# Graph attention on one core: where the sum of rows and terms is kept, and which engine scales it by a fifth

**Profiler page.** The page is one execution under the profiler, slowest core; times in us unless marked ns, Lnnn a source line. Parts: engine busy times, 40 slices in busy tenths (PEclk is TensorE's granted clock), DMA queues, the critical chain, the costliest instruction groups (busy, mean ns, idle before and its releaser), DMA issues.

```text
span 8470.1 us, 173848 instructions
## 1 busy us (share of the span) xinstructions
PE 6797.5 (80%) x43333; PEld 4403.0 (52%) x43334; DVE 5069.7 (60%) x14634; ACT 3344.0 (39%) x10389; POOL 4723.4 (56%) x5386
## 2 busy tenths in 40 slices
PE   4999999987777877788777877777767777677775
PEld 2444447984445544444444445555545555455554
DVE  5888885213122221222111238999989999889999
ACT  1000113102222211112111127778867778666675
POOL 0000000004777767777777757777657777477774
PEclk9999999998999988889788889999989999899998
DMA  1000116861333322222222223333323333233332
GB/s 47 8 23 39 47 54 268 306 226 54 86 90 90 93 67 60 60 60 63 59 60 60 60 55 93 95 93 94 87 77 93 94 93 92 70 92 92 93 94 67
DMA packets 501742, 731.49 MB, mean 86 GB/s; under 512 B 128746, under 2 KB 406594, under 8 KB 485013
## 3 DMA queue, kind: packets, MB, share of 16 engines
q1 hardware_dynamic: 350484, 414.14, 14.8%
q0 software_dynamic: 150528, 308.58, 13.7%
HBM read 597.78 MB, written 124.32 MB: 85 GB/s over the span
## 4 chain that ended last, share of the span: by engine, by line
PE 26%; issue 22%; POOL 22%; DVE 17%; DMA 8%; DVEq 2%; POOLq 2%; ACTq 1%; ACT 0%; SPq 0%
POOL rows_and_onehots L573 21%; PE ps L875 14%; DMA rows_and_onehots<-node_table,idx 8%; PE ps L906 5%; DVE ps L1525 3%; DVE w L1514 2%; PE ps L969 2%; DVE hr L1562 2%; DVE sval L1507 1%; PE ps L901 1%; DVE maxima_in_parts L1485 1%; DVE maxima_in_parts L1548 1%; DVE maxima_in_parts L1496 1%; POOLq L595 1%; DVE maxima_joined L1469 1%
## 5 line engine op out<-in xcount | busy, mean ns | idle before, releaser
L573 POOL DMA_INDIRECT rows_and_onehots<-node_table,idx x4704 | 4574.1, 972 | 1399.3 <-issue 1192.8
L1375 DVE TENSOR_TENSOR agg<-agg,ps 128x128 f32 x660 | 190.2, 288 | 2164.9 <-PE ps L857 2136.2
L708 ACT ACTIVATE w<-ps 128x512 f32<-128x512 f32 x663 | 395.9, 597 | 2444.5 <-PE ps L969 2444.5
L568 POOL COPY idx<-src_g 128x8 int32 (+1 forms) x594 | 131.8, 222 | 2196.4 <-DMA node_table<-hr 2179.2
L969 PE MATMUL ps<-rows_and_onehots,ident 128*128 x1326 | 839.9, 720 | 603.5 <-POOLq L583 602.3
L857 PEld LDWEIGHTS ps<-rows_and_onehots,w 128*128 128x128 f32 x5280 | 776.5, 217 | 451.7 <-issue 391.2
L1067 PE MATMUL ps<-w_L_gnn_We,hr 128*128 128x512 f32 x1344 | 808.6, 686 | 67.9 <-DMA w<-turned_onehots_bf 39.9
L806 ACT ACTIVATE hr<-iota_d,dloc 128x128 f32<-128x128 f32 x2724 | 860.4, 386 | 1.6 <-ACT xrb L774 0.6
L961 PE MATMUL ps<-w_L_conv_edge,ea 65*128 65x512 f32 x1326 | 810.6, 697 | 27.1 <-DMA ea<-in_ea 17.5
L857 PE MATMUL ps<-rows_and_onehots,w 128*128 128x128 f32 x5280 | 814.1, 304 | 0.0
L1078 PE MATMUL ps<-hr,rows_and_onehots 128*128 128x132 f32 (+1 forms) x5280 | 768.3, 289 | 2.1 <-DVE hr L1562 2.1
(11 more groups left out here) (236 smaller groups left out, 11194.2 us busy)
## 6 DMA issues: line engine op xcount, KB each, us to landing
w<-turned_onehots_bf SPq DMA_DIRECT2D x672, 128.0 KB
rows_and_onehots<-node_table,idx POOLq DMA_INDIRECT x4704
hr<-in_ea SPq DMA_DIRECT2D x672, 64.0 KB
w<-adjacency_turned SPq DMA_DIRECT2D x26, 1600.0 KB, 7.4
adjacency<-rows_and_onehots SPq DMA_DIRECT2D x25, 1600.0 KB, 5.2
adjacency_turned<-rows_and_onehots SPq DMA_DIRECT2D x25, 1600.0 KB, 13.1
rows_and_onehots<-adjacency_turned SPq DMA_DIRECT2D x24, 1600.0 KB, 7.6
turned_onehots_bf<-w SPq DMA_DIRECT2D x224, 128.0 KB, 1.8
```

The lines of the kernel that those rows point to most:

```text
L573: pool.indirect_dma_start(out=G[q][:, (i % CH) * D:(i % CH + 1) * D], out_offset=None, in_=table[:, :], in_offset=bass.IndirectOffsetOnAxi ...
```

**Old kernel.**

| what | value |
|---|---|
| median time | 8478.68 us |
| profiled execution, its own time | 8471.84 us |
| its span in the trace | 8470.1 us |
| PE busy | 6797.5 us (80%) |
| VectorE (DVE) busy | 5069.7 us (60%) |
| GpSimd (POOL) busy | 4723.4 us (56%) |
| ScalarE (ACT) busy | 3344.0 us (39%) |
| mean granted TensorE clock | 0.925 of full speed |

**Task.**

```python
def _gatv2(x, src, dst, ea, Wl, bl, Wr, br, We, att, b, concat):
    n = x.shape[0]
    h, c = att.shape
    xl = (x @ Wl + bl).reshape(n, h, c)
    xr = (x @ Wr + br).reshape(n, h, c)
    e = (ea @ We).reshape(-1, h, c)
    m = xl[src] + xr[dst] + e
    m = jnp.where(m > 0, m, 0.2 * m)
    s = jnp.einsum('ehc,hc->eh', m, att)
    smax = jax.ops.segment_max(s, dst, num_segments=n)
    ex = jnp.exp(s - smax[dst])
    den = jax.ops.segment_sum(ex, dst, num_segments=n)
    alpha = ex / den[dst]
    out = jax.ops.segment_sum(xl[src] * alpha[:, :, None], dst, num_segments=n)
    out = out.reshape(n, h * c) if concat else out.mean(axis=1)
    return out + b
```

**Change tried.** The sum of gathered rows and term is written back into the term's PSUM bank instead of into SBUF (`msg`). ScalarE has a new function, `fifth_of`, that reads it and writes a fifth of it to `msg` in SBUF; it stands in ScalarE's loop between the rescale of step s-1 and the exponential of step s. VectorE's rectifier becomes a tensor-tensor maximum of the two. A new semaphore "fifth" joins ScalarE's work and VectorE's. In the GIN passes several semaphores are merged into "virtual_node", "up" and "up_out", with wait values to match; the orders they impose are the same.

```diff
-        GAT = [sems(f"gat {l} edges", "projected", "summed", "leaky", "attended", "score",
+        GAT = [sems(f"gat {l} edges", "projected", "summed", "fifth", "leaky", "attended", "score",
...
                 act.wait_ge(stored, IN_TABLE[f"gat {l} edges"])
+                term = [bank(1), bank(2)]
...
-                def body(s, u, S=S, H=H, C=C, KH=CH * H, rescale=rescale):
+                def fifth_of(s, u, S=S):
+
+                    act.wait_ge(S["summed"], s + 1)
+                    act.activation(msg[u % 2], term[u % 2], ACT.Identity, scale=0.2).then_inc(S["fifth"], 1)
+
+                def body(s, u, S=S, H=H, C=C, KH=CH * H, rescale=rescale, fifth_of=fifth_of):
                     if on(s - 1):
                         rescale(s - 1, (u - 1) % RING)
+                    if on(s + 3):
+                        fifth_of(s + 3, (u + 3) % RING)
                     if on(s):
                         act.wait_ge(S["max_drop"], s + 1)
...
-                    dve.tensor_tensor(msg[u % 2], rows_of_step(u), term[u % 2],
+                    dve.tensor_tensor(term[u % 2], rows_of_step(u), term[u % 2],
                                       ALU.add).then_inc(S["summed"], 1)
...
                 def leak(s, u):
-                    dve.wait_ge(S["summed"], s + 1)
-                    dve.scalar_tensor_tensor(out=term[u % 2], in0=msg[u % 2], scalar=0.2, in1=msg[u % 2], op0=ALU.mult,
-                                             op1=ALU.max).then_inc(S["leaky"], 1)
+                    dve.wait_ge(S["fifth"], s + 1)
+                    dve.tensor_tensor(term[u % 2], term[u % 2], msg[u % 2], ALU.max).then_inc(S["leaky"], 1)
```

**Forecast.** The prediction took a loop of VectorE's rectifier and ScalarE's list to bound attention steps: 155 us for the two four-head passes plus 10 for the one-head pass, about 165 us together, giving 8645 us, range 8570 to 8720.

**Outcome.** The edit cost 2.2% of the run time.

The kernel after the change took 8667.27 us (median of 8 runs, 8663.98 to 8670.88), beside 8478.6 us for the kernel before (8 runs, 8472.84 to 8484.66). The ratio is 1.0221, 95% interval 1.021 to 1.0233: slower by 188.7 us. The profiled execution took 8667.06 us and has a span of 8665.3 us.

The account below looks back on a forecast made before the run.

Parts of the forecast that it names:

- The loop, forecast at 5.12 us: Attention passes with four heads: rectifier to exponentials 0.80, through rescale 3.68, new scaling 0.60 us; a step takes about 5.12 us.
- What a step costs on average: Passes with four heads: step from 4.81 to about 5.12 us, 68 us a pass, 137 us for two.
- The allowance of 18 us: Passes with four heads: register loads or late gathers still add, raising 137 us for the two to 155.
- The pass with one head: Third attention pass: rescale is one instruction, some 0.7 us less; loop 4.4 to 4.5 us, cost 10 us.
- VectorE saves nothing: Attention passes, VectorE: sum and rectifier stay two 128x512 instructions of the same size, 0.68 us each; saving nothing.
- way to the other side: Attention steps: scaling hides in ScalarE's idle time, PSUM sum shorter, gathers less disturbed; 0.1 us a step, 8410 us; faster 0.06.
- The merged semaphores: GIN passes: the merged semaphores order the same work and cost nothing.

**Why the prediction was right, and where its sizes were off.**

**The main cause.** The kernel became 188.7 us slower (8478.6 to 8667.27 us) because VectorE's rectifier now waits for ScalarE's new scaling (a fifth of the sum), and the scaling stands behind the rescale in ScalarE's list. Together they close a loop of 5.10 us: rectifier and delta (scores less the running maximum, which ScalarE's exponentials read) 0.81, ScalarE's exponentials, one-hots and rescale 3.68, scaling and hand-over 0.61. With the scaling put ahead of the rescale and nothing else moved, the kernel took 8493.13 us, so that 174 us hang on the order. With about the same ScalarE work at the same place, but VectorE as before and its rectifier not waiting for the scaling, it took 8496.16 us. So neither the amount of work nor its place in the list is enough: it takes the wait as well.

**The loop, forecast at 5.12 us.** The prediction built it from three distances of the trace of before (0.80, 3.68 and 0.60 us and a few hundredths). The usual turn measured 5.10 us; this step held in each of its terms. What made it possible was to ask what ends ScalarE's idle time, not how much there was: 0.83 us a step would have held 0.60 us of work, and did in the kernel whose rectifier did not wait for it. With the wait, delta, which ends the idle time, comes later by as much as the new work delays the rectifier.

**What a step costs on average.** The prediction held that VectorE works back to back at 4.81 us a step, and subtracted this mean from the loop of 5.12. It got 68 us a pass with four heads, 155 us for two with an allowance for register loads and late gathers. The passes grew by 83.4 and 86.8 us, 170 together. The mean hides two kinds of turns. Before the change the usual turn was 4.46 us from rectifier to rectifier, and waits put 0.36 us a step on it, to 1069.7/222 = 4.82; VectorE was not back to back. After it the mean was 1153.1/222 = 5.19 us, 0.09 us on top of the loop. Every fourth turn VectorE reloads registers: from 5200 to 6100 us after the change 122 of 172 turns took 5.09 or 5.10 us and 37 took 5.31 to 5.33. That is 0.22 us in one turn of four, 0.055 of the 0.09 us a step. VectorE's waits for TensorE's term are another part (49.4 us over the three passes, 26.0 before), at a granted clock of 0.91 of full speed in that stretch instead of 0.97. Most of the earlier waits hid under the longer loop or went with the gathers' relief (below), not all. The allowance of 18 us was the mis-sized term; 33 us was needed.

**The pass with one head.** Forecast at 10 us, with a loop of 4.4 to 4.5 us, as its rescale is one instruction instead of four. It grew by 13.1 us (1050.5 to 1063.6), and its usual turn became 4.49 us (4.27 or 4.28 before). So the loop was right here too, but that the size came near is partly luck. With VectorE's new instructions and no scaling this pass took 1035.2 us, 15.3 less than before, so the scaling cost 28.4 us here, and a gain that the sum did not have took half of it back.

**"VectorE saves nothing."** For VectorE's own instructions that held: the sum went from 684 to 693 ns and the rectifier from 680 to 700 ns. The step missed that the old rectifier held up GpSimd's gathers. With VectorE's new instructions alone and no scaling by ScalarE, so that the maximum is taken with whatever the buffer holds, the kernel took 8437.74 us, 42 us less than the kernel before. The prediction named such relief only in its way to the other side and gave it no weight in the sum. It was real, but in the passes with four heads the longer loop left nothing of it to see. Counted from the kernel with that relief, the scaling and its place cost 8667.27 - 8437.74 = 229.5 us, and with the scaling ahead of the rescale 55.4 us are left.

**The merged semaphores.** Forecast to cost nothing; with them alone the kernel took 8479.48 us, ratio 0.9999.

In sum: forecast +165 us, measured +188.7 us. The mechanism was right. The waits on top of the loop were put 15 us too low and the third pass 3 us. The 5 us that are left lie between the medians and what the passes grew by in the two profiles, and are less than the scatter of single runs (the eight runs of before spread over 11.8 us).

What stays open: the best form of the moved kernel. It carries both the relief of the gathers and ScalarE's extra work and ends 13.6 us above the kernel before; whether another place or split of the scaling keeps the 42 us was not tried.

**What to carry to other kernels.**

Before giving work to an engine that idles, look at what ends its idle time, and whether that will come to depend on the new work. In the kernel whose rectifier did not wait for the scaling, ScalarE's idle time took the work in at a cost of 16.6 us, although the work stood ahead of the wait in a list that runs in order. Where the event that ends the idle time depends on the new work, that event comes later too, and the idle time is not used up (334.0 us of 365.3 stayed): close the loop on paper then, and add the distances from start to start around it. Here they gave the usual turn within 0.02 us, while the busy shares would have said that there was room. That sum is a usual turn and not yet a mean step: the mean step of before (4.82 us) already held 0.36 us of waits on top of its usual turn, and 0.09 us stayed on top of the new one.

When such a loop closes, try another order first: run first what another engine waits for, and the work nobody waits for soon (here the rescale) behind it.

**What the runs showed of the hardware.**

A gather issued by GpSimd that begins about when VectorE runs a scalar-tensor-tensor of 128x512 with both tensor inputs in SBUF is held up. Those that began from 0.06 us ahead of its start to 0.48 us behind it took 1.29 us on average against 0.95 for the others (89 and 582 gathers, 5200 to 6100 us of the kernel before), and the held-up ones ended 1.49 to 1.59 us behind its start. With a tensor-tensor in its place that has one input in PSUM, those that begin in the same stretch took 0.95 us as well. The Trainium skill, "SBUF — State Buffer", section "Who interferes with whom", says that a VectorE instruction with two SBUF inputs contends with a GpSimd instruction that reads SBUF; these runs agree, in that the delay is there with two SBUF inputs and gone with one. They do not separate where the operands lie from the form of the instruction, as both changed together. The kernel with the new VectorE instructions and no scaling took 42 us less of 8480, and in it the sum waited 46.5 us less for gathers over the three passes. Its sum also writes to PSUM instead of SBUF, which was not tried apart, but no gather was held up at the sum: 95 that began while the old one ran (one input in PSUM, output in SBUF) took at most 0.97 us.
